# Near products made with the powers, gates parked in memory, and a scan of three operations a step

## The diff under test

- The near products of groups 0 to 12 are made in the state stage, three groups behind the powers; their results `Y` lie where the gates lay. Groups 13 to 15 stay in the output stage.
- To make room, the gates are stored to memory in the first stage (four parts of 1 MB) and read back in the output stage.
- The sines run two groups ahead of their use, not one; the bank of transposed powers is a ring of three, not four.
- 1 + D is added to the tap of lag zero by one more small product for each pair of features; GpSimd's product with D and DVE's addition of it go away, and ACT copies the turned result.
- A step of the scan is three operations (512, 256 and 256 elements a partition), not four of 256.
- X is loaded at the start of the output stage.
- The 20 clearings of 1 MB are split 6, 3 and 11 over first, state and mix stage; before 7 and 13 over the first two.

```diff
 # first stage, scalar engine
+                def park(q):
+                    own = slice(q * QC, (q + 1) * QC)
+                    act.wait_ge(g_ready, (q + 1) * QC)
+                    act.dma_start(g0_dram[:, own, :], G0[:, own, :]).then_inc(parked, 16)
+                    if c > QC and c % QC == 1:
+                        park(c // QC - 1)
+                park(QUARTERS - 1)
+                act.wait_ge(parked, 16 * QUARTERS)
...
 # state stage, vector engine
+                turn(2)
+                fraction(1)
                 for g in range(NG):
+                    if g + 3 < NG:
+                        turn(g + 3)
                     if g + 2 < NG:
-                        turn(g + 2)
-                    if g + 1 < NG:
-                        fraction(g + 1)
+                        fraction(g + 2)
                     magnitudes(g)
                     powers(g)
...
 # state stage, scalar engine
+                near_integer(2)
+                trig(1)
                 for g in range(NG):
...
-                        act.copy(VT[:, q, :, :], vtp[:, q, :, :]).then_inc(vt_ready, 1)
-                    if g < NG - 1:
-                        trig(g + 1)
+                        act.copy(VT[:, q, :, :], vtp[:, (4 * g + q) % 3, :, :]).then_inc(vt_ready, 1)
+                    if g + 2 < NG:
+                        trig(g + 2)
...
+                    if g >= 3:
+                        act.wait_ge(yt_ready, g - 2)
+                        act.copy(Y[:, g - 3, :, :], yt[:]).then_inc(yt_taken, 1)
...
 # state stage, tensor engine
+                        last = pe.matmul(ktp[k0:k0 + 2, h // 4, :], D2[:, :, g * GH + h], ident[:], start=False, stop=True)
...
+                def near(g):
+                    pe.wait_ge(loaded[g % 2], 32 * (g // 2) + 32)
+                    if g:
+                        pe.wait_ge(yt_taken, g)
+                    for h in range(GH):
+                        k0 = 32 * (h % 4)
+                        for q in range(2):
+                            last = pe.matmul(yt[k0:k0 + NC, 2 * q + h // 4, :], XN4[:, :, q, g * GH + h],
+                                             table[g % 2][:, q, h, :], start=True, stop=True)
+                    last.then_inc(yt_ready, 1)
...
+                    if g >= 3:
+                        near(g - 3)
...
 # output stage, scalar engine
-                act.dma_start(d1[:], d_skip.partition_broadcast(P)).then_inc(d_in, 16)
+                for i, part in enumerate(parts):
+                    act.dma_start(G0[:, part, :], g0_dram[:, part, :]).then_inc(g_in[i], 16)
+                for i, part in enumerate(parts):
                     act.dma_start(X[:, part, :], x[0].rearrange("(c s) d -> s c d", s=P)[:, part, :]
                                   ).then_inc(x_in[i], 16)
...
+                for g in range(NE_):
+                    act.wait_ge(yt_ready, g + 1)
+                    act.copy(Yt[:, NN + g, :, :], yt[g % 2][:]).then_inc(yt_taken, 1)
+                for i, part in enumerate(parts):
+                    act.wait_ge(g_in[i], 16)
+                    act.activation(G0[:, part, :], G0[:, part, :], ACT.Silu).then_inc(gated, 1)
+                for g in range(NG):
+                    act.wait_ge(tr_ready, g + 1)
+                    act.copy(XN5[:, :, g * GH:(g + 1) * GH, :], tr[g % 2][:]).then_inc(y_ready, 1)
...
 # output stage, GpSimd
-                    pool.wait_ge(yt_ready, g + 1)
-                    pool.tensor_tensor(XN4[:, :, :, own], XN4[:, :, :, own],
-                                       D4[:, :, own].unsqueeze(1).to_broadcast([P, NC, 2, GH]), ALU.mult
-                                       ).then_inc(skip_ready, 1)
...
 # output stage, vector engine
-                    ve.tensor_tensor(a[:], before, WR[:], ALU.mult).then_inc(link, 1)
-                    ve.tensor_tensor(q_[:], before[:, ::-1, :], WQ[:], ALU.mult).then_inc(link, 1)
-                    ve.wait_ge(link, 3 * n + 1)
-                    ve.tensor_tensor(a[:], a[:], here, ALU.add).then_inc(link, 1)
-                    ve.wait_ge(link, 3 * n + 3)
-                    ve.tensor_tensor(here, a[:], q_[:], ALU.add).then_inc(stepped, 1)
+                    ve.tensor_tensor(both[:], before.unsqueeze(1).to_broadcast([P, 2, 2, P]), W4[:], ALU.mult).then_inc(link, 1)
+                    ve.wait_ge(link, 2 * n + 1)
+                    ve.tensor_tensor(a[:], both[:, :, 0, :], both[:, :, 1, :], ALU.add).then_inc(link, 1)
+                    ve.wait_ge(link, 2 * n + 2)
+                    ve.tensor_tensor(here, here, a[:], ALU.add).then_inc(stepped, 1)
```

More of the change, by code:

```diff
@@ L45 @@
 SENT_EARLY = 27
-CLEARS, CLEARS_FIRST = SLOTS // 1024, 7
+CLEARS, CLEARS_FIRST, CLEARS_SECOND = SLOTS // 1024, 6, 9
+NN = NG - 3
 class Chain:
@@ L126, in stage_norm_gate0_and_constants @@
 def stage_norm_gate0_and_constants(nc, x, weight, disha, log_a_re, a_im, c_re, c_im, log_dt, ident, XN, G0, zero, xs_dram,
-                                   turns, EAA, EAB, CM, MB, MI2, WR, WQ):
+                                   g0_dram, turns, EAA, EAB, CM, MB, MI2, W4):
     KD = D // P
@@ L359, in _ @@
                 for r in range(2):
-                    tt(WR[:, r, :], v["mag"], v["xr"], mul)
-                tt(WQ[:, 0, :], v["mag"], v["xi"], mul)
-                ts(WQ[:, 1, :], WQ[:, 0, :], -1.0, None, mul)
+                    tt(W4[:, r, r, :], v["mag"], v["xr"], mul)
+                tt(W4[:, 0, 1, :], v["mag"], v["xi"], mul)
+                ts(W4[:, 1, 0, :], W4[:, 0, 1, :], -1.0, None, mul)
                 tt(v["t1"], v["re"], v["e1"], mul)
@@ L398, in _, with stage_s4d_states @@
                     ts(CM[q, :, 1, g], v["cti"][q, :], -1.0, None, mul)
-def stage_s4d_states(nc, turns, EAA, EAB, CM, MB, MI2, ident, XN, S, zero, xs_dram, v_dram, kp_dram):
+def stage_s4d_states(nc, d_skip, turns, EAA, EAB, CM, MB, MI2, ident, XN, Y, S, zero, xs_dram, v_dram, kp_dram):
     with Core(nc) as k:
@@ L419, in stage_s4d_states @@
         t1, t2 = k.sb("c_t1", [P, 2, GH, NC - 1]), k.sb("c_t2", [P, 2, GH, NC - 1])
-        vtp = k.ps("c_vtp", [P, 4, 4, P])
+        table = [k.sb(f"c_table{b}", [P, 2, GH, P]) for b in two]
+        D2 = k.sb("c_d2", [P, 2, P])
+        vtp = k.ps("c_vtp", [P, 3, 4, P])
+        yt = k.ps("c_ytp", [P, 4, P])
         bt = k.ps("c_bt", [P, 2, 2, 2, NST])
@@ L433, in stage_s4d_states @@
         padded, cleared = k.sem("c_padded"), k.sem("c_cleared")
+        d2_blank, d2_in, d2_ready = k.sem("c_d2_blank"), k.sem("c_d2_in"), k.sem("c_d2_ready")
+        loaded, yt_ready, yt_taken = [k.sem(f"c_loaded{b}") for b in two], k.sem("c_yt_ready"), k.sem("c_yt_taken")
         lags = lag[:].unsqueeze(1).to_broadcast([P, GH, P])
@@ L454, in _ @@
                 pool.sem_inc(lag_ready, 1)
+                pool.memset(D2[:], 0.0).then_inc(d2_blank, 1)
                 link(pool.memset(S[:, 0, :, :], 0.0))
+                pool.wait_ge(d2_in, 16)
+                pool.tensor_scalar(D2[:], D2[:], ident[:, P - 1:P], None, ALU.add).then_inc(d2_ready, 1)
             @block.vector
@@ L577, in turn_powers @@
                     for m in range(2 * GH):
-                        if g and m % 4 == 0:
-                            pe.wait_ge(vt_ready, 4 * (g - 1) + m // 4 + 1)
-                        last = pe.transpose(vtp[:, m // 4, m % 4, :], V[g % 2][:, m // GH, m % GH, :], ident[:])
+                        n = 4 * g + m // 4
+                        if n >= 3 and m % 4 == 0:
+                            pe.wait_ge(vt_ready, n - 2)
+                        last = pe.transpose(vtp[:, n % 3, m % 4, :], V[g % 2][:, m // GH, m % GH, :], ident[:])
                         if m % 4 == 3:
@@ L586, in taps @@
                     pe.wait_ge(kt_clear, 1)
+                    pe.wait_ge(d2_ready, 1)
                     if g:
@@ L591, in taps @@
                         for r in range(2):
-                            last = pe.matmul(ktp[k0:k0 + 2, h // 4, :], CM[:, g * GH + h, r, :], V[g % 2][:, r, h, :],
-                                             start=(r == 0), stop=(r == 1))
+                            pe.matmul(ktp[k0:k0 + 2, h // 4, :], CM[:, g * GH + h, r, :], V[g % 2][:, r, h, :],
+                                      start=(r == 0), stop=False)
+                        last = pe.matmul(ktp[k0:k0 + 2, h // 4, :], D2[:, :, g * GH + h], ident[:], start=False, stop=True)
                     last.then_inc(kt_ready, 1)
@@ L635, in store_taps, with load_table @@
                         sp.dma_start(rows[q, g, :, :, 0:P], ktb[g % 2][q:q + 97:32, :, :]).then_inc(kp_stored[g % 2], 16)
+                def load_table(g):
+                    sp.wait_ge(kp_stored[g % 2], 32 * (g // 2) + 32)
+                    if g >= 2:
+                        sp.wait_ge(yt_ready, g - 1)
+                    for i in range(2):
+                        sp.dma_start(table[g % 2][:, i, :, :], toeplitz(kp_dram, g, i)).then_inc(loaded[g % 2], 16)
+                sp.wait_ge(d2_blank, 1)
```

(66 more changed lines are left out.)

37 lines of the change are left out of this document (17 added, 20 removed).

## What the kernel has to compute

```python
Ct = C * (exp(dtA) - 1) / A            # 256 features x 64 states, complex
V  = exp(dtA[:, :, None] * l)          # powers, l = 0 .. length-1
K  = 2 * real(einsum('hn,hnl->hl', Ct, V))
y  = causal convolution of xn with K, feature by feature
z  = y + xn * D
r  = xn + z
s  = layernorm(r) * ln_w + ln_b
g  = silu(xn @ weight.T + pooled(xn) @ disha)
x1 = x + s * g
```

## Where the time went without the edit

| what | us |
|---|---|
| median of three runs | 1429.07 |
| the profiled execution / its span | 1429.19 / 1427.4 |
| first stage | 0 to 68 |
| state stage | 68 to 243 |
| output stage | 243 to 394 |
| mix stage | 394 to about 470 |
| last near product starts | 306.74 |
| L785 waits for X until | 327.86 |

### Its profile

One profiled execution on the slowest core, in us unless ns is written; L12 is line 12 of the kernel. 1 busy time (PEld: TensorE's weight loads), 2 busy tenths in 40 slices (PEclk: granted clock), 3 DMA queues, 4 the chain that ended last, 5 costly groups with the idle time before them and its releaser, 6 DMA issues. The chain is left out here.

```text
span 1427.4 us, 22564 instructions
## 1 busy us (share of the span) xinstructions
PE 1057.3 (74%) x7056; PEld 770.8 (54%) x7056; DVE 1110.0 (78%) x1950; ACT 526.7 (37%) x1039; POOL 591.1 (41%) x445
## 2 busy tenths in 40 slices
PE   5556654564505998999579989989989998577776
PEld 4445554453402447777236666767666666355554
DVE  7868885954588786999698887979797989377776
ACT  4477775210043464333113323333333323233332
POOL 0200000007900147775355435261707081877775
PEclk9868787557657999999889999999999999789998
DMA  8145653999334114553237676767676866277665
GB/s 283 65 177 200 216 197 108 292 325 317 105 104 162 31 48 141 180 178 137 99 127 228 199 233 200 236 199 235 195 242 186 252 211 211 87 218 217 211 210 155
DMA packets 244964, 264.67 MB, mean 185 GB/s; under 512 B 22016, under 2 KB 229248, under 8 KB 242816
## 3 DMA queue, kind: packets, MB, share of 16 engines
q1 hardware_dynamic: 195808, 191.27, 43.0%
q10 hardware_dynamic: 36768, 38.54, 8.0%
q0 software_dynamic: 12288, 33.57, 7.4%
HBM read 166.57 MB, written 96.73 MB: 184 GB/s over the span
## 5 line engine op out<-in xcount | busy, mean ns | idle before, releaser
L1749 POOL TENSOR_TENSOR j_acc<-j_acc,j_pr 128x1024 f32<-128x1024 f32 x80 | 190.3, 2379 | 13.5 <-DVEq L1818 2.4
L1629 PEld LDWEIGHTS j_hp<-j_xT,j_wa 128*128 128x128 f32 x1280 | 155.5, 192 | 9.0 <-issue 5.1
L1629 PE MATMUL j_hp<-j_xT,j_wa 128*128 128x128 f32 x1280 | 156.3, 275 | 0.6 <-issue 0.5
L1902 POOL DMA_INDIRECT m_gt<-slots_out,GIDX x128 | 137.0, 1071 | 41.4 <-issue 38.7
L1129 POOL DMA_INDIRECT slots_in<-g_xr,SIDX x108 | 119.1, 1103 | 65.3 <-issue 64.7
L1654 PE MATMUL j_slot<-K,SH 128*128 128x512 f32 x224 | 114.6, 628 | 21.6 <-DVE j_prod L1779 12.8
L1654 PE MATMUL j_slot<-V,SH 128*128 128x512 f32 x224 | 114.8, 632 | 21.1 <-DVE j_pr L1810 16.9
L1787 DVE TENSOR_REDUCE j_sc<-j_prod 128x32 f32<-128x1024 f32 x104 | 127.7, 1228 | 3.6
L1749 POOL TENSOR_TENSOR j_acc<-j_pr 128x1024 f32<-128x1024 f32 x8 | 18.8, 2352 | 269.6 <-DVEq L1818 269.6
L581 PE MATMUL c_vtp<-ident,c_v 128*128 128x128 f32 x256 | 49.8, 375 | 82.8 <-DVE c_v L493 82.8
L1703 ACT COPY j_ob<-j_op 128x512 f32<-128x512 f32 x80 | 46.9, 586 | 162.4 <-PE j_op L1641 162.4
(11 more groups left out here) (302 smaller groups left out, 2434.1 us busy)
## 6 DMA issues: line engine op xcount, KB each, us to landing
j_wa<-in_L_ffn_W_dram SPq DMA_DIRECT2D x320, 128.0 KB, 2.2
slots_in<-zero SPq DMA_DIRECT2D x20, 1024.0 KB, 5.6
j_xs<-slots_in SPq DMA_DIRECT2D x80, 256.0 KB
j_wb<-in_L_ffn_W_dram SPq DMA_DIRECT2D x160, 128.0 KB, 2.7
slots_out<-j_ob ACTq DMA_DIRECT2D x80, 256.0 KB, 3.1
v_powers<-c_v SPq DMA_DIRECT2D x16, 1024.0 KB, 4.0
e_table<-padded_taps SPq DMA_DIRECT2D x32, 512.0 KB, 7.3
e_table<-v_powers SPq DMA_DIRECT2D x32, 512.0 KB, 6.3
```

Source lines behind the costliest of these rows:

```text
L1629: last = pe.matmul(hp[b][:, i, own], WA[b][:, t, i, d, :], xT[b][:, d, own], start=(d == 0), stop=(d == KD - 1))
L1749: pool.tensor_tensor(dst, first[:], PR[n % NPR][:], ALU.add).then_inc(folded, 1)
L1902: pool.indirect_dma_start(gt[b][:, n, :], None, o_dram, bass.IndirectOffsetOnAxis(GIDX[:, j, n:n + 1], 0)).then_inc(got[b], 16)
```

## Expected

No engine was taken as full: a chain from powers to next sines paced the state stage, and the scan alone decided far's start. 1429 - 18 - 20 + 1 = 1392 us; predicted 1391 us, 1372 to 1411.

## Timing with the edit

The edit saved 4.5% of the run time.

The kernel got faster by more than predicted: 1365.67 us (median of four, 1364.93 to 1370.18) against 1430.34 us before, a ratio of 0.9551 with a 95% interval of 0.9521 to 0.9580. The profiled execution took 1365.34 us with a span of 1363.6 us, 63.8 us less than the span of before (1427.4 us). The prediction was 1391 us, with 1372 us as its lower end.

The account below looks back on a forecast made before the run.

Parts of the forecast that it names:

- the state stage was paced by a chain and would be opened by the sines: State stage: sines two groups ahead open the chain from powers to next sines; 10.2 to 8.8 us a group, 18 us net.
- The longer start: State stage: starting with sines two groups ahead costs about 3 us, taken off the 21 us gained over 15 groups.
- near products and D taps would be free in that stage: State stage: they add about 2.5 us a group to PE and 0.6 us to ACT; all three engines want about 8.
- a step of three operations wins nothing over one of four: Output stage, scan: three operations, one twice as wide, take about 1.6 us a step again, against 1.59 before.
- the part from the first far product on would fall from 84 to about 48 us: Output stage: far no longer waits for X or GpSimd's third pass, paced by tables and PE; 36 us less.
- GpSimd's 32 operations would hold the scan for about 30 us: Output stage: GpSimd's gate work takes turns with DVE during the scan; far starts near 326 instead of 309.68, 16 us later.
- parking the gates costs about 1 us and the clearings nothing: Whole kernel: parking the gates adds 1 us; the clearing moved to the mix is hidden.
- a slower kernel would come from GpSimd's hold and from tables keeping the groups at 10.2 us: Scan held longer by GpSimd and state-stage groups held at 10.2 us by table loads: 1436 us; slower given 0.05.

## Afterwards

### Why the prediction was right in direction and wrong in size

The measured 64.7 us have two main causes. First, the state stage: making the sines two groups ahead of their use instead of one broke the chain that paced it, DVE's powers waiting for ScalarE's sines. With the sines alone put back to one ahead, the powers came every 10.16 us instead of 8.43 and the stage ended at 243.7 us instead of 219.5, where it had ended before the change (243.2): 24 us. Second, the output stage, 39.1 us shorter (151.4 to 112.3 us). Putting D into the taps, which leaves GpSimd two operations a group and not three, took 11.6 us off this stage of the kernel before; loading X first as well brought 3.1 us; the rest, 24.4 us, came with moving thirteen near products into the state stage, together with the gates' way through memory and the scan of three operations. A pair of kernels with GpSimd held out of the scan, which differ in the same three things, gives 23.0 us for that step.

Point by point:

- That the state stage was paced by a chain and would be opened by the sines: right. It was forecast at 18 us, less 1 us for parking the gates; 23.7 us were measured for both. The term was mis-sized: 8.8 us a group were forecast, 0.8 us above the 8 us of work that the prediction gave each engine; 8.43 were measured, as the chain opened fully and DVE came to 96% busy, 8.1 us a group. The longer start (4.3 us against 3) and the shorter tail (from the last store of powers to the end of the stage 10.1 us against 11.5) nearly cancel.
- That near products and D taps would be free in that stage: right. With the sines one group ahead and both in it, the stage ended within 0.5 us of before, though ten clearings had left it as well. They add less to PE than the 2.5 us a group that were forecast: PE was busy 7.4 us a group in that run and 6.2 us before, at a granted clock of 0.86 against 0.80.
- That a step of three operations wins nothing over one of four: right while GpSimd is away. Both scans then end 50 to 51 us into the stage; the step took 1.65 us against 1.59. With all 32 operations of GpSimd beside it the scan of three lost 30.4 us and that of four 35 us, in runs that differ in more than the scan.
- That the part from the first far product on would fall from 84 to about 48 us: right in size, 84.9 to 48.7. But about half of GpSimd's work lay in this part, which the prediction had placed in the scan; with none of it there the part took 52.6 us, so the size was met partly by luck.
- That GpSimd's 32 operations would hold the scan for about 30 us, so that far would start 16 us later than before: this is the step that failed. Far started 2.9 us earlier, and that is 19 of the 25 us by which the forecast missed; the state stage accounts for nearly all of the rest. The mechanism is right: DVE's operation takes 1.37 us beside GpSimd and 0.42 alone, and when ScalarE was made to prepare gates and X first, GpSimd began 12.9 us into the stage, all 32 operations met the scan, it lasted 80.5 us instead of 50.0, far started at 81 us and the output stage took 133.5 us, where the prediction's terms give 82.5 and 131 us. What was wrong is the time at which GpSimd begins. The prediction let nearly all of its work fall into the scan; in fact it began 42.7 us into the stage, because ScalarE makes the gates only after its copies of the three near products left, and the third of these products started 38 us in, when its table had landed beside 8 MB of gates and X on full DMA engines (337 GB/s, share 1.02). By then 25 of the 30 steps were done and one begun. Only the last 14 operations of the scan met GpSimd, and the scan ended 13 us later than it does without GpSimd, not 30; the rest of GpSimd's work fell beside the far products, where DVE was busy 29.43 of 48.8 us. The prediction gave these 8 MB no time in this stage, and that they kept GpSimd away was luck and no part of the forecast.
- That parking the gates costs about 1 us and the clearings nothing: right as far as the traces show; the state stage began 0.7 us later and the mix stage was 0.5 us shorter. What reading the gates back costs the output stage was put at nothing and is not shown by itself.
- That a slower kernel would come from GpSimd's hold and from tables keeping the groups at 10.2 us, priced at 1436 us: neither came, and no term that was given adds up to that price. The forecast of 1391 us also stands 1 us below its own sum of 1392.

Two things are not settled. One is why the far products take 52.6 us with GpSimd already done and 48.7 us beside 29.39 us of its work; their tables' transfers were not varied. The other is why D in the taps alone made the state stage of the kernel before end 2.7 to 5.1 us earlier.

### What to carry to other kernels

When no engine is full and one engine's output must go round two others before it is wanted again, run the stage's slow function one more step ahead before moving anything: here it gave 24 us and made room for the work that was moved in. Before an operation of DVE with both inputs in SBUF is put beside GpSimd, price the overlap from a measured row (here 0.95 us, in one run 1.1 us, for each GpSimd operation of 512 elements a partition), and then find from the trace when GpSimd can really begin; that time, not the price, decided this case. Work that can wait belongs beside the stretch where DVE waits for another engine, and an input loaded earlier may free GpSimd at the wrong moment (23.3 us won, 20.2 us lost here).

### What was not expected of the hardware

- A transfer's time under a full load: with gates, X and tables issued together half a near table, 512 KB, took a median of 18.4 us from issue to landing, and one gate part of 1 MB 12.3 us, in this view of the changed kernel's DMA issues in the first 25 us of the output stage:

```profile
G<-gates ACTq DMA_DIRECT2D x4, 1024.0 KB, 12.3
X<-in_L_attn_x_dram ACTq DMA_DIRECT2D x4, 1024.0 KB, 19.7
e_table<-padded_taps SPq DMA_DIRECT2D x6, 512.0 KB, 18.4
```

In the kernel before, such halves took a median of 7.3 us over the stage. The queues' issue was slow too: the fourth half took 13.95 us to issue, so that the last half of the third table was issued only 20 us into the stage. The delay of the third table is what kept GpSimd off the scan.

- In the changed kernel scan operations of 256 and of 512 elements lose the same to GpSimd: 1.37 against 0.42 us, and 1.64 against 0.69 us, 0.95 us each. So the form of the scan can matter only while GpSimd runs beside it: the changed kernel had four whole steps left at that time, and one operation fewer in each is, as an estimate from these rows, 4 x 0.95 = 3.8 us less; no pair of runs here isolates it.
- The granted clock, a mean between its two levels of 1.2 and 2.4 GHz, was higher where PE's work was fuller: 0.52, all but the lower level, in the scan's stretch with PE busy 6.19 of 42.5 us; 0.80 in the state stage before (PE busy 93.21 of 154 us), 0.92 after (103.66 of 132 us). The changed kernel with the sines one group ahead had 0.86 with PE busy 112.85 of 154 us, and its powers came at the old pace (10.16 us against 10.21), so that rise of the clock did not shorten the stage by itself.
